# Four cross-attention layers on eight cores: layer 1's q products ahead of its attention, transposes of maxima one step later, identity products in two waits

## The chip, the cores and the metric

The kernel runs as one program on the eight cores of one Trainium2 chip. Each core has TensorE (PE, matrix products), VectorE (DVE), ScalarE (ACT), GpSimd (POOL) and SyncE (SP, which here issues transfers). The metric is the device time of the slowest core in microseconds, as a median over runs. The program has no step in which the cores wait for each other: two cores share a batch entry, and each computes its half of the output.

## What is computed

Four layers follow each other on a hidden state x of 4 x 512 x 512 and a context of the same size, in fp32. Layers 0, 2 and 3 have 16 heads of 32, layer 1 has 32 heads of 16 over 8 key/value heads and an additive mask. The core of the reference, biases and reshapes left out:

```python
# layer 0
x0 = x + attend(layer_norm(x) @ q_w, ctx @ k_w, ctx @ v_w) @ cproj_w
x0 = x0 + gelu(layer_norm(x0) @ fc_w) @ proj_w
# layer 1: grouped heads
scores = einsum('bkgld,bksd->bkgls', q, k) * scale + mask
x1 = layer_norm(einsum('bkgls,bksd->bkgld', softmax(scores), v) @ Wo + x0)
# layer 2
x2 = x1 + tanh(gate) * (attend(x1 @ Wq.T, layer_norm(ctx) @ Wk.T, layer_norm(ctx) @ Wv.T) @ Wo.T)
# layer 3: queries from x2, keys and values from ctx and x2 (1024 keys, key mask), scores / 32
h = concatenate([ctx, x2])
a = attend(x2 @ q_w, (h @ kv_w)[..., 0], (h @ kv_w)[..., 1]) @ out_w + x2
out = gelu(rmsnorm(a) @ mlp_w1) @ mlp_w2 + x2
```

`attend` is softmax of q k^T, times v, over 16 heads.

## The kernel before

**Number format.** A product of fp32 operands is three products of high and low parts (`split_product`, L1005 to L1007: high x high, high x low, low x high), over four chunks of 128 rows of the contraction, so 12 matmuls of 512 columns give one tile. Weights arrive as 1 MB each (L737, issued by ACT) and are split in four quarters: ACT makes the high part (L1320), DVE or POOL the low part (L741).

**Attention.** Queries and keys go to PE as stacked high and low parts (`qs`, `ks`), brought in place by SP's transfers (L851, L855). A softmax needs the maximum of each query's scores first. So every score is computed twice: once with queries on partitions, for the maximum (`emax`, L1113, before the attention, in the four score banks, read by DVE at L1529, L1533, L1537; `max`, L1123, during the attention, in one of two ring banks, read by DVE at L1547 and L1550), and once with keys on partitions, for use (`score`, L1154, with the maxima as further rows of the contraction). When the last pair of a unit (four heads in layers 0, 2 and 3; in layer 1 a group of heads) has been reduced, `maxT` (L1134) transposes the maxima through a ring bank, DVE splits them (L1562, L1563) and SP carries them to the stacks. ACT takes the exponential (L1358) of a score of 1024 columns into `pt`; in layer 1 it first copies the mask into the score bank (L1264). PE multiplies by v (`pv`, L1184 in layer 1, L1205 and L1207 elsewhere).

**Layer 1** has 8 such units of 4 groups; a group is two scores and one pv step. q products exist four times, each for two units.

**Order.** One list, `STEPS`, holds all steps in the order in which they were written out, and every engine goes through it and issues its own share of each step. A wait of one engine on another is a semaphore. `layer_steps` makes the list of a layer: `in_parts` cuts the products named in `WOVEN` in quarters (`part`) and puts an `early` piece behind each quarter beyond the first `FIRST` ones; `EARLY` says how many pairs are reduced early; the remaining ones, from `late`, are handed out to the groups of the attention by the counts of `FILL`. `Q1_AT` puts q2 and q3 of layer 1 among them, at places 30 and 65. `with_splits` then places each weight's load behind the last use of the slot that it takes, and its four splits some microseconds (by a table of estimated PE times) ahead of its first use. `PARTS_OF` says which buffers the halves of a q or k product wait in before POOL has made the low part (L932), `STACKS_AT` at which step SP moves them.

**Around the rest of the change.** At the start of layer 0, and in layer 3 between attention and MLP, a norm (DVE statistics, POOL's power L921, DVE L1439) is followed by four steps of PE transposes `xT` (L1069). `biased` is POOL's x + bias of the MLP's last addition (L964). ACT's gelu is L1380; DVE splits its result at L1502 and L1503 for the down products (L1246 to L1248, into the score banks). L1518 is DVE's evacuation of a v product.

## Time and profile before

| | us |
|---|---|
| median of 3 runs | 774.68 |
| lowest, highest of them | 772.53, 797.24 |
| the profiled execution | 780.77 |
| its span on the slowest core (core 6); the others 766.7 to 775.5 | 778.6 |
| PE busy / DVE / ACT / POOL | 88% / 56% / 48% / 21% |
| share of PE in the chain that ended last | 59% |

Busy times are read with care: matmuls are pipelined, and a busy PE may be at its lower clock. The profile lists, over the span in 40 slices, the granted clock of PE in tenths: 9 or 10 in most, 7 at some 270 to 290 us, at 370 to 400 us and near 730 us. In what follows a window's row has the five engines' busy time in the order PE, weight loads, DVE, ACT, POOL.

### The profile page before, as it was taken

What the parts mean: (1) busy time and instruction counts of PE and PEld (TensorE: products, weight loads), DVE (VectorE), ACT (ScalarE), POOL (GpSimd) and SP (SyncE); (2) the same over time, 40 slices, a digit from 0 to 9 for tenths busy, and PEclk for the clock granted to TensorE, in tenths of its full rate; (3) what the DMA queues carried; (4) which work ended last, traced back from release to release, by engine and by line L of the source; (5) the groups of instructions that cost most, each with busy time, mean ns of one, the idle gap of its engine ahead of it and who ended that gap; (6) DMA issues with size and microseconds to landing.
All of it is one profiled execution on the core that took longest, in us unless ns stands there. A gap on an engine that the chain in (4) does not pass through costs nothing.

```text
span 778.6 us, 10158 instructions; the slowest of 8 cores (766.7 to 778.6 us)
## 1 busy us (share of the span) xinstructions
PE 682.1 (88%) x3648; PEld 433.6 (56%) x3648; DVE 434.4 (56%) x820; ACT 376.2 (48%) x507; POOL 160.9 (21%) x140
## 2 busy tenths in 40 slices
PE   6778999899999878888788889879998889897798
PEld 4555334778888643333333466634357666554787
DVE  4757662568541376676664364936424833753663
ACT  5503664052431436777977424256625125752541
POOL 2303421112003700010321012736102111310100
PEclk9889999899999969999977999989999999999799
DMA  8396000483333610011100133770006636100440
GB/s 264 69 222 188 31 2 1 121 231 109 108 109 110 174 50 7 2 56 57 53 2 2 33 88 87 164 218 2 2 2 160 153 106 200 27 3 0 172 152 28
DMA packets 38479, 69.35 MB, mean 89 GB/s; under 512 B 3358, under 2 KB 6111, under 8 KB 38432
## 3 DMA queue, kind: packets, MB, share of 16 engines
q1 hardware_dynamic: 23120, 38.83, 19.9%
q10 hardware_dynamic: 15312, 29.89, 11.8%
q8 instruction: 31, 0.51, 0.3%
q14 instruction: 16, 0.13, 0.1%
HBM read 40.75 MB, written 0.52 MB: 53 GB/s over the span
## 4 chain that ended last, share of the span: by engine, by line
PE 59%; DVE 18%; DMA 9%; ACT 6%; issue 5%; POOL 1%; SPq 1%; ACTq 0%; DVEq 0%; POOLq 0%
PE bank L1005 8%; PE bank L1007 7%; PE bank L1006 7%; PE score_banks L1154 6%; PE bank L1123 5%; PE bank L1205 5%; DVE mcol L1533 5%; PE bank L1207 4%; PE bank L1184 3%; ACT pt L1358 3%; PE score_banks L1246 3%; PE score_banks L1248 3%; PE score_banks L1247 3%; DVE bank L1547 2%; DMA w<-in_down 2%
## 5 line engine op out<-in xcount | busy, mean ns | idle before, releaser
L1358 ACT ACTIVATE pt<-score_banks 128x1024 f32<-128x1024 f32 x160 | 159.6, 1019 | 96.0 <-PE score_banks L1154 80.7
L1547 DVE CUSTOM_DVE_ANT_0 bank<-bank,wide 128x512 f32<-128x512 f32 x108 | 73.4, 708 | 32.1 <-PE bank L1123 31.6
L1550 DVE TENSOR_REDUCE mcol<-bank 128x1 f32<-128x512 f32 x96 | 64.6, 686 | 47.5 <-PE bank L1123 46.8
L1320 ACT ACTIVATE w_high<-w 128x512 fp32r<-128x512 f32 (+1 forms) x116 | 67.1, 615 | 37.8 <-DMA w<-in_o 11.3
L1005 PE MATMUL bank<-x_high,w_high 128*128 128x512 f32 (+1 forms) x208 | 77.4, 372 | 3.8 <-ACT denT L1380 1.1
L1006 PE MATMUL bank<-x_high,w_low 128*128 128x512 f32 (+1 forms) x208 | 75.0, 361 | 0.0
L1007 PE MATMUL bank<-x_low,w_high 128*128 128x512 f32 (+1 forms) x208 | 74.8, 360 | 0.0
L741 POOL TENSOR_TENSOR w_low<-w,w_high 128x512 fp32r<-128x512 f32 (+1 forms) x44 | 53.6, 1234 | 80.1 <-ACT w_high L1320 79.8
L1533 DVE TENSOR_REDUCE mcol<-score_banks 128x2 f32<-128x1024 f32 x48 | 56.5, 1223 | 23.9 <-PE score_banks L1113 23.9
L932 POOL TENSOR_TENSOR part_full<-part_full,part_high 128x512 fp32r<-128x512 f32 (+1 forms) x21 | 26.5, 1263 | 175.8 <-ACT part_high L1340 175.8
L741 DVE TENSOR_TENSOR w_low<-w,w_high 128x512 fp32r<-128x512 f32 x72 | 53.1, 766 | 16.3 <-ACT w_high L1320 16.1
L1264 ACT ACTIVATE score_banks<-mask_raw 128x1024 f32<-128x1024 f32 x48 | 49.3, 1028 | 18.7 <-DVE mcol L1529 17.2
L1123 PE MATMUL bank<-ks 64*128 64x512 f32 x108 | 47.1, 493 | 12.3 <-DVE mcol L1547 10.6
L1205 PE MATMUL bank<-pt,v 128*32 128x512 f32 (+1 forms) x512 | 55.4, 504 | 1.4 <-ACT pt L1358 0.7
L1154 PE MATMUL score_banks<-qs,ks 99*128 99x512 f32 (+1 forms) x192 | 51.2, 373 | 5.8 <-ACT pt L1358 4.4
L1578 DVE STREAM_TRANSPOSE denT<-bank 128x512 f32<-128x512 f32 (+1 forms) x20 | 13.3, 663 | 74.9 <-PE bank L1207 50.2
L1207 PE MATMUL bank<-pt,ones 128*32 128x512 f32 (+1 forms) x512 | 53.9, 493 | 0.0
L1005 PEld LDWEIGHTS bank<-x_high,w_high 128*128 128x128 f32 x208 | 41.6, 200 | 14.3 <-issue 2.8
L1123 PEld LDWEIGHTS bank<-ks 64*128 64x128 f32 x108 | 19.4, 198 | 52.6 <-issue 52.2
L1154 PE MATMUL score_banks<-ks 64*128 64x512 f32 x128 | 40.1, 508 | 9.1 <-ACT score_banks L1264 5.0
L1006 PEld LDWEIGHTS bank<-x_high,w_low 128*128 128x128 f32 x208 | 41.7, 201 | 5.1
L1007 PEld LDWEIGHTS bank<-x_low,w_high 128*128 128x128 f32 x208 | 41.5, 199 | 5.4
(171 smaller groups left out, 1252.3 us busy)
## 6 DMA issues: line engine op xcount, KB each, us to landing
w<-in_up ACTq DMA_DIRECT2D x7, 1024.0 KB, 6.2
ks<-part_high SPq DMA_DIRECT2D x24, 256.0 KB, 4.3
w<-in_down ACTq DMA_DIRECT2D x6, 1024.0 KB, 5.3
ks<-pt SPq DMA_DIRECT2D x18, 256.0 KB, 4.0
w<-in_o ACTq DMA_DIRECT2D x4, 1024.0 KB, 8.9
qs<-part_high SPq DMA_DIRECT2D x14, 256.0 KB, 4.3
ks<-part_full SPq DMA_DIRECT2D x12, 256.0 KB, 4.5
w<-in_q ACTq DMA_DIRECT2D x3, 1024.0 KB, 6.9
```

Of the source, the lines that this page charges most:

```text
L741: return engine.tensor_tensor(low, whole, high.bitcast(F32), ALU.subtract)
L1005: nc.tensor.matmul(o, high, m_high, start=(c == 0), stop=False)
L1006: nc.tensor.matmul(o, low, m_high, start=False, stop=False)
L1007: last = nc.tensor.matmul(o, high, m_low, start=False, stop=(c == NC - 1))
L1123: nc.tensor.matmul(o[:, :], q_head(g, j)[rows, t * P:(t + 1) * P], k_of(g, h, kh)[rows, :], start=True, stop=True).then_inc(ring_full[Fals ...
L1154: last = nc.tensor.matmul(o, k_of(g, kt // NT, kh)[rows, kt % NT * P:(kt % NT + 1) * P], q_head(g, j)[rows, 0:L.queries], start=n != 1 or ...
L1205: nc.tensor.matmul(num[rows, 0:L.queries], v_at(n, kt)[:, f0:f0 + 32], p_, start=kt == 0, stop=kt == L.kt - 1)
L1207: last = nc.tensor.matmul(den[rows, 0:L.queries], ones[:, :], p_, start=kt == 0, stop=kt == L.kt - 1)
L1320: nc.scalar.activation(high_of[SLOT[i]][:, c, 0:width(i)], weight_slot(i)[:, c, :], ACT.Copy).then_inc(w_high_done, 1)
L1358: nc.scalar.activation(pt[:, i % PTB], score_banks[:, 2 * (i % 2):2 * (i % 2) + 2, :], ACT.Exp, scale=L.scale).then_inc(exp_done, 1)
L1533: nc.vector.tensor_reduce(mcol[:, g % 2, h, L.qt * j + t:L.qt * j + t + 2], early_bank(e), AX.X, ALU.max).then_inc(emax_done, 1)
L1547: nc.vector.tensor_tensor_reduce(bank[:, :], bank[:, :], wide[:, 0, t, :], 1.0, LOWEST, ALU.add, ALU.max, col).then_inc(free_of(step), 1)
```

## The change

Five things, of which the diff shows the core (the functions' other lines stay).

1. `closes` of a unit is put behind the next pair, not behind the unit's own last one; where a unit's last pair is the last early one, `maxT` comes first among the late steps (for it the first count of `FILL` goes up by one in layers 0, 2 and 3, and layer 3's `K3_AT` places by one).
2. Layer 1: q2 and q3 join the woven products ahead of the attention, between v3 and v1 (v2, which was behind them, is woven too); 12 pairs are early instead of 10; none of the 32 groups has a q product. The two new tiles wait in chunks 2 and 3 of `at` and `at_high`, and SP stacks q2 and q3 at the end of units 1 and 3.
3. With that, `with_splits` puts the loads of weights 16 and 17 (layer 2's k and v) at the first unit of layer 1's attention, and their eight splits there, where they were in units 4 and 5.
4. `warm`: 14 products of the identity with four copies of it, 512 columns each, into the bank `num` ahead of layer 0's first transposes, and 24 ahead of those of layer 3's MLP.
5. `biased` of the MLP goes behind up1, in layer 0 behind the norm of layer 2's context too.

```diff
-         "q0 q1 v3 v1",
+         "q0 q1 v3 q2 q3 v1 v2",
...
-FIRST = (15, 15, 12, 20)
-EARLY = (16, 10, 16, 16)
+FIRST = (15, 12, 12, 20)
+EARLY = (16, 12, 16, 16)
...
-Q1_AT = (30, 65)
...
-        (6, 5, 4, 5, 4, 5, 4, 5, 4, 4, 4, 5, 4, 5, 4, 5, 4, 4, 4, 5, 4, 4, 4, 5, 4, 4, 2, 0, 0, 0, 0, 0),
+        (4, 4, 4, 4, 4, 4, 4, 4, 4, 4, 4, 4, 4, 4, 4, 4, 4, 4, 5, 4, 4, 4, 5, 4, 4, 4, 5, 0, 0, 0, 0, 0),
...
     def early(count):
-        return [[("emax", n, *p)] + closes(*p) for p in pairs[:count]]
+        out, closing = [], []
+        for p in pairs[:count]:
+            out.append([("emax", n, *p)] + closing)
+            closing = closes(*p)
+        return out
 
     def late(count):
-        out = []
+        out = closes(*pairs[count - 1])
...
-        steps += [k(2), ("stats", 0, "x"), ("norm", 0, "x"), k(3)] + [("xT", 0, "z", c) for c in range(NC)] + [("keys",)]
+        steps += [k(2), ("stats", 0, "x"), ("norm", 0, "x"), k(3), ("warm", 14)] + [("xT", 0, "z", c) for c in range(NC)] + [("keys",)]
...
-        first_unit = len([p for p in pairs if p[0] == 0])
-        steps += in_parts(woven, early(done)[:first_unit], FIRST[n])
-        steps += [s for piece in early(done)[first_unit:] for s in piece]
-        steps += [("part", v(2, 3), c) for c in range(NC - 1)] + [v(2, 3)]
+        steps += in_parts(woven, early(done), FIRST[n])
...
-        steps += [("norm", n, "mid")]
+        steps += [("norm", n, "mid")] + ([("warm", 24)] if n == 3 else [])
...
-        steps += [("xT", n, "mid", c) for c in range(NC)] + [("biased", n, "down")]
+        steps += [("xT", n, "mid", c) for c in range(NC)]
...
-            if n == 0 and name == "up1":
-                steps.append(("norm", 2, "ctx"))
+            if name == "up1":
+                steps += ([("norm", 2, "ctx")] if n == 0 else []) + [("biased", n, "down")]
...
-PARTS_OF = ((0, 1, 2, 3, 4, 5), (0, 1), (0, 1, 4), (0, 1, 2, 3, 4, 5))
+PARTS_OF = ((0, 1, 2, 3, 4, 5), (0, 1, 0, 6, 7), (0, 1, 4), (0, 1, 2, 3, 4, 5))
...
-             ("q", 0, 2): (("q", 0, 2), ("k", 0, 3, 0))}
+             ("q", 0, 2): (("q", 0, 2), ("k", 0, 3, 0)),
+             ("q", 1, 2): (), ("heads", 1, 1): (("q", 1, 2),), ("q", 1, 3): (), ("heads", 1, 3): (("q", 1, 3),)}
...
+        parts += [(at[:, c, :], at_high[:, c, :].bitcast(F32)) for c in (2, 3)]
...
+                ident_4 = ident_r.rearrange("p (o s) -> p o s", o=1).broadcast_to([P, NC, P])
...
+                    if kind == "warm":
+
+                        pe.wait_ge(gate_set, 1)
+                        for _ in range(step[1]):
+                            nc.tensor.matmul(num[:, :], ident_r[:, :], ident_4, start=True, stop=True)
```

PE's order in layer 0, before, at the end of the first unit (the eighth pair, L1113, then maxT, then the next quarter of q3):

```order
L1113 MATMUL score_banks<-ks,qs 128x512 x2
L1005 MATMUL bank<-x_high,w_high 128x512
L1006 MATMUL bank<-x_high,w_low 128x512
L1007 MATMUL bank<-x_low,w_high 128x512
L1113 MATMUL score_banks<-ks,qs 128x512 x2
L1134 MATMUL bank<-ident,mcol 16x128
L1005 MATMUL bank<-x_high,w_high 128x512
L1006 MATMUL bank<-x_high,w_low 128x512
L1007 MATMUL bank<-x_low,w_high 128x512
L1113 MATMUL score_banks<-ks,qs 128x512 x2
```

and after (the lines are 3 to 8 higher; L1121 is the pair, L1142 maxT):

```order
L1121 MATMUL score_banks<-ks,qs 128x512 x2
L1008 MATMUL bank<-x_high,w_high 128x512
L1009 MATMUL bank<-x_high,w_low 128x512
L1010 MATMUL bank<-x_low,w_high 128x512
L1121 MATMUL score_banks<-ks,qs 128x512 x2
L1142 MATMUL bank<-ident,mcol 16x128
L1008 MATMUL bank<-w_high,ctx_high 128x512
L1009 MATMUL bank<-w_high,ctx_low 128x512
L1010 MATMUL bank<-w_low,ctx_high 128x512
L1121 MATMUL score_banks<-ks,qs 128x512 x2
```

The eighth pair is the first row of the piece after; a ninth stands behind it, and maxT behind that one.

PE's order in layer 3 at the end of the second unit, before:

```order
L1113 MATMUL score_banks<-ks,qs 128x512 x2
L1005 MATMUL bank<-ctx_high,w_high 128x512
L1006 MATMUL bank<-ctx_high,w_low 128x512
L1007 MATMUL bank<-ctx_low,w_high 128x512
L1113 MATMUL score_banks<-ks,qs 128x512 x2
L1134 MATMUL bank<-ident,mcol 8x128
L1005 MATMUL bank<-w_high,x_high 128x512
L1006 MATMUL bank<-w_high,x_low 128x512
L1007 MATMUL bank<-w_low,x_high 128x512
L1005 MATMUL bank<-w_high,x_high 128x512
```

and after, at the place where maxT is now (L1162 is the score, L1213 and L1215 its products with v):

```order
L1008 MATMUL bank<-w_high,x_high 128x512
L1009 MATMUL bank<-w_high,x_low 128x512
L1010 MATMUL bank<-w_low,x_high 128x512
L1008 MATMUL bank<-w_high,x_high 128x512
L1009 MATMUL bank<-w_high,x_low 128x512
L1010 MATMUL bank<-w_low,x_high 128x512
L1162 MATMUL score_banks<-qs,ks 128x256 x4
L1142 MATMUL bank<-ident,mcol 8x128
L1162 MATMUL score_banks<-qs,ks 128x256 x4
L1213 MATMUL bank<-pt,v 32x256 x4
L1215 MATMUL bank<-pt,ones 32x256 x4
```

maxT has gone past the products of v and q (48 matmuls, from `w_high,x_high` on) to behind the first score.

ACT's order at the start of layer 1's attention, before (L1264 is the mask, L1358 the exponential):

```order
L1345 ACT_TABLE_LOAD
L1345 ACTIVATE table<-minus_half 128x1
L1264 ACTIVATE score_banks<-mask_raw 128x1024 x2
L1358 ACTIVATE pt<-score_banks 128x1024
L737 DMA w<-in_v 128x4x512
L1358 ACTIVATE pt<-score_banks 128x1024
L1264 ACTIVATE score_banks<-mask_raw 128x1024
L1358 ACTIVATE pt<-score_banks 128x1024
L1264 ACTIVATE score_banks<-mask_raw 128x1024
L1358 ACTIVATE pt<-score_banks 128x1024 x2
```

and after, where both come with the lines L1272 and L1366, and L1328 is the split of a weight:

```order
L1353 ACTIVATE table<-minus_half 128x1
L1272 ACTIVATE score_banks<-mask_raw 128x1024 x2
L1366 ACTIVATE pt<-score_banks 128x1024
L739 DMA w<-in_k 128x4x512
L739 DMA w<-in_v 128x4x512
L1366 ACTIVATE pt<-score_banks 128x1024
L1272 ACTIVATE score_banks<-mask_raw 128x1024
L1328 ACTIVATE w_high<-w 128x512
L1366 ACTIVATE pt<-score_banks 128x1024
L1272 ACTIVATE score_banks<-mask_raw 128x1024
L1366 ACTIVATE pt<-score_banks 128x1024
L1328 ACTIVATE w_high<-w 128x512
```

The two loads stand at the first exponential; the first split comes one exponential and one mask behind them.

POOL's order in layer 0's MLP, before (`x<-x,row_a` is `biased`, the second `rstd` belongs to the norm of the context):

```order
L932 TENSOR_TENSOR part_full<-part_full,part_high 128x512
L964 TENSOR_TENSOR x<-x,row_a 128x512 x4
L921 TENSOR_TENSOR rstd<-var,minus_half 128x4
L976 TENSOR_TENSOR mask_low<-mask_raw,mask_high 128x1024
L741 TENSOR_TENSOR w_low<-w,w_high 128x512 x9
```

and after:

```order
L934 TENSOR_TENSOR part_full<-part_full,part_high 128x512
L923 TENSOR_TENSOR rstd<-var,minus_half 128x4
L966 TENSOR_TENSOR x<-x,row_a 128x512 x4
L978 TENSOR_TENSOR mask_low<-mask_raw,mask_high 128x1024
L743 TENSOR_TENSOR w_low<-w,w_high 128x512 x9
```

The four additions have changed places with the norm's power.

## Rows read from the trace of the kernel before

**Rows 1.** Busy time in a dense stretch; columns: engine busy (xcount), clock, DMA share, GB/s

```profile
220.00:240.00 20.00, 20.00 (x87) 16.58 (x86) 8.69 (x15) 7.03 (x12) 1.30 (x1) 0.96 0.30 105
```

**Rows 2.** Waits of PE: line, waited for, us in total, times, longest

```profile
PE bank L1069 <- DVEq L1442: 11.2, 2, 6.9
...
PE bank L1134 <- DVE mcol L1533: 5.3, 4, 1.3
...
PE bank L1134 <- DVE mcol L1537: 4.7, 2, 2.3
```

**Rows 3.** Timeline (start, us, engine line), layer 0's early maxima: DVE and PE

```profile
53.36 3.53 DVE L1533 TENSOR_REDUCE mcol<-score_banks 128x2 f32<-128x1024 f32 x3 [0.40 <-PE score_banks L1113]
...
58.43 4.72 DVE L1533 TENSOR_REDUCE mcol<-score_banks 128x2 f32<-128x1024 f32 x4 [0.58 <-PE score_banks L1113]
...
68.88 0.28 PE L1134 MATMUL bank<-ident,mcol 128*16 128x128 f32 x1 [1.32 <-DVE mcol L1533]
...
69.70 1.09 PE L1154 MATMUL score_banks<-qs,ks 99*128 99x512 f32 x4
```

**Rows 4.** Timeline of layer 3's early maxima, and busy time at 627 to 631

```profile
614.26 0.38 PE L1134 MATMUL bank<-ident,mcol 128*8 128x128 f32 x1 [2.33 <-DVE mcol L1537]
...
616.16 1.22 DVE L1533 TENSOR_REDUCE mcol<-score_banks 128x2 f32<-128x1024 f32 x1 [0.90 <-PE score_banks L1113]
...
626.72 0.27 PE L1134 MATMUL bank<-ident,mcol 128*8 128x128 f32 x1 [2.34 <-DVE mcol L1537]
...
627.00:631.00 4.00, 4.00 (x12) 3.12 (x12) 0.56 (x2) 0.00 (x0) 0.00 (x0) 0.61 0.76 164
```

**Rows 5.** Timeline of layer 1 ahead of its attention: SyncE's queue, DVE, ACT

```profile
264.37 0.53 SPq L855 DMA_DIRECT2D ks<-part_full  x1
...
270.07 0.69 DVE L1529 CUSTOM_DVE_ANT_0 score_banks<-score_banks,wide 128x512 f32<-128x512 f32 x1
...
284.49 1.97 ACT L1264 ACTIVATE score_banks<-mask_raw 128x1024 f32<-128x1024 f32 x2 [17.22 <-DVE mcol L1529]
287.64 1.02 ACT L1358 ACTIVATE pt<-score_banks 128x1024 f32<-128x1024 f32 x1 [1.18 <-PE score_banks L1154]
```

**Rows 6.** Timeline of PE, groups of products with v (L1184) of layer 1

```profile
308.41 1.06 PE L1184 MATMUL bank<-pt,vone 128*32 128x512 f32 x8
...
328.38 1.06 PE L1184 MATMUL bank<-pt,vone 128*32 128x512 f32 x8
...
347.19 1.07 PE L1184 MATMUL bank<-pt,vone 128*32 128x512 f32 x8
...
385.56 1.94 PE L1184 MATMUL bank<-pt,vone 128*32 128x512 f32 x8
...
393.01 1.94 PE L1184 MATMUL bank<-pt,vone 128*32 128x512 f32 x8
...
407.09 1.94 PE L1184 MATMUL bank<-pt,vone 128*32 128x512 f32 x8
```

**Rows 7.** Weight loads: issue to landing of v's, and of all of L737

```profile
w<-in_v ACTq DMA_DIRECT2D x3, 1024.0 KB, 5.5
...
DMA to landing us min/median/max: 4.0/7.0/15.8
```

**Rows 8.** Timeline of DVE, POOL and PE in layer 0's MLP

```profile
171.80 0.69 DVE L1503 TENSOR_TENSOR hid_low<-rden,hid_high 128x512 fp32r<-128x512 f32 x1
...
172.47 6.58 POOL L964 TENSOR_TENSOR x<-x,row_a 128x512 f32<-128x512 f32 x4 [24.58 <-DMA row_a<-in_L_xattn_proj_b]
...
176.25 1.66 DVE L1503 TENSOR_TENSOR hid_low<-denT,hid_high 128x512 fp32r<-128x512 f32 x1
...
190.86 2.30 DVE L1439 TENSOR_SCALAR v<-v,mv,rstd 128x512 f32<-128x512 f32 x4 [1.13 <-POOL rstd L921]
...
195.07 0.39 PE L1006 MATMUL bank<-x_high,w_low 128*128 128x512 f32 x1
```

**Rows 9.** Chain that ended last, in order of time, in layer 3's MLP

```profile
723.08 8.91 DMA w_raw<-in_up
```

More of the change, by code:

```diff
@@ L117 @@
 WOVEN = ("q0 q1 v0 q2 v1 q3 v2 v3",
-         "q0 q1 v3 v1",
+         "q0 q1 v3 q2 q3 v1 v2",
          "q0 k1 q2 q1 k2 k3 q3",
          "k0b q0 v4 k1 q1 k1b k2b q2 k2 v5 v6 q3 v7")
-FIRST = (15, 15, 12, 20)
-EARLY = (16, 10, 16, 16)
-Q1_AT = (30, 65)
+FIRST = (15, 12, 12, 20)
+EARLY = (16, 12, 16, 16)
 K3_AT = (3, 5)
-FILL = ((3, 3, 4, 3, 4, 4, 2, 3, 4, 4, 0, 0, 0, 0, 0, 0),
[3 rows of a table removed]
+FILL = ((4, 3, 4, 3, 4, 4, 2, 3, 4, 4, 0, 0, 0, 0, 0, 0),
[3 rows of a table added]
 def turns_between(turns, products):
@@ L208, in layer_steps @@
     fill = late(done)
-    for place, step in {1: [(Q1_AT[0], q(2)), (Q1_AT[1], q(3))], 3: [(K3_AT[0], k(3)), (K3_AT[1], k(3, 1))]}.get(n, []):
+    for place, step in {3: [(K3_AT[0] + 1, k(3)), (K3_AT[1] + 1, k(3, 1))]}.get(n, []):
         fill.insert(place, step)
@@ L506, in build @@
         hi_done, lo_done = sem("hi_done"), sem("lo_done")
-        split_stacked = [sem(f"split_stacked{i}") for i in range(2 + PTB)]
+        split_stacked = [sem(f"split_stacked{i}") for i in range(4 + PTB)]
         krows_in, rows1_in = sem("krows_in"), sem("rows1_in")
@@ L1047, in _ @@
                     kind, n = step[0], step[1] if len(step) > 1 else None
-                    L = LAYERS[n] if n in (0, 1, 2, 3) and kind not in ("split", "load") else None
-                    if kind in ("xT", "aT"):
+                    L = LAYERS[n] if n in (0, 1, 2, 3) and kind not in ("split", "load", "warm") else None
+                    if kind == "warm":
+                        pe.wait_ge(gate_set, 1)
+                        for _ in range(step[1]):
+                            nc.tensor.matmul(num[:, :], ident_r[:, :], ident_4, start=True, stop=True)
+                    elif kind in ("xT", "aT"):
                         if kind == "xT":
```

4 rows, old and new, of the table FILL are left out of this document.

## The prediction

> **What bounds the kernel now.** I read the page first, then the list of waits of TensorE (PE), then the timelines of single engines where those waits lie. The profiled execution took 780.77 us, of them 778.6 in the span of the slowest core; the median of the three runs shown is 774.68 us. So the differences that I work out are taken off 774.68, and what stands outside the span (2.2 us) is left alone. PE is busy 88% of the span and sets most of the end. In dense stretches it issues 87 products of 512 columns in 20 us, 0.23 us each [rows 1]. What can be won is where it stands still or runs at the lower clock. The change touches four such places.
>
> First, the transposes of the unit maxima (maxT, L1134). In the list of waits PE stands before them 5.3 us in four waits for the reduction L1533 (layers 0 and 2) and 4.7 us in two for L1537 (layer 3) [rows 2]. Second, layer 1's early maxima, where VectorE (DVE) sets the pace. Third, layer 1's attention, from 287.64 on. Fourth, PE's two waits for a norm ahead of its transposes L1069, 11.2 us together, the longer 6.9 [rows 2].
>
> **The change part by part.**
>
> *maxT one step later.* In layer 0 PE reaches maxT behind the eighth early pair, waits some 1.3 us, and only then does the product part and the next pair. Three reductions of DVE end at 56.89, the next starts at 58.43 [rows 3]. Now the ninth pair is issued ahead of maxT. DVE goes on at 56.89 and does the two small operations of maxT (about 0.6 us, part of the same gap) behind it: 58.43 - 56.89 - 0.6 = 0.9 us won. The same pattern stands in layer 2's first unit: 0.9. At the second unit of layer 0 the wait of 1.32 us ended at 68.88 and the scores came at 69.70 [rows 3]; now they need only the last reduction (about 68.85): 0.85. In layer 2 the scores followed maxT at once, so 0.1.
>
> In layer 3 a combination of the columns (L1537) comes in between: PE stands 2.33 us, and DVE's next reduction starts only at 616.16 [rows 4]. Afterwards it starts when DVE has done the combination, 614.2, and the two small operations follow: 616.16 - 614.2 - 0.6 = 1.4, plus 0.3 for DVE's next gap: 1.7. Behind the second unit PE stands 2.34 us, then runs its products for v and q with only 12 matmuls in 4.00 us at a granted 0.61 [rows 4]; at 0.23 us each they would take 2.8. Now those products follow the last pair at once, and maxT comes behind the first score: 2.5 us, the wait and the start of the stream. The lower clock cost another 4.00 - 12 x 0.23 = 1.2 us; I count about half, 0.7, since the clock may fall elsewhere. Sum of the part: 0.9 + 0.85 + 0.9 + 0.1 + 1.7 + 2.5 + 0.7 = **-7.6 us**. Nothing waits longer for it: the rows of maxima are first needed some groups later.
>
> *Layer 1, ahead of attention.* Before, DVE's loop over ten early pairs ran from 270.07 to 284.46, some 1.30 us for each pair; the exponential of the first score started at 287.64, behind the last product of v [rows 5]. Now q2, q3 and v1 are split in quarters of 0.69 us (three matmuls) between twelve pairs. Pair 0 comes three quarters earlier (2.05 us), but needs q0's stack, whose last transfer was issued at 264.37 [rows 5]; with about 3 us for it (an estimate) DVE starts near 268.2. Twelve pairs (15.6), one evacuation of v (0.65) and maxT (0.62) end at 285.1. The masks (0.98 each) are placed by 286.1, and the first exponential starts near 286.8: **-0.8 us**, with two q products and two pairs more behind it (bounds 0 and -1.5). The q products cost PE 12 x 0.23 = 2.8 us each; what hides them is DVE's pace. Uncovered they would be 5.5 us.
>
> *Layer 1's attention.* I take the start of each unit's fourth group of products with v (L1184); a unit has eight scores and four such groups. Unit 1, which holds q2, took 19.97 us, unit 2 18.81, units 3 to 5 together 59.90, 19.97 each [rows 6]. In unit 3 stands q3; in units 4 and 5 ScalarE (ACT) also splits eight quarters of weights 16 and 17, and there eight matmuls of L1184 take 1.94 us instead of 1.06, the lower clock [rows 6]. Without q and without those splits I give the five units 18.6 each (near unit 2): 98.68 - 93.0 = **-5.7 us**. Unit 6 gets three more late maxima (10 before, 13 now) of 0.23 to 0.46 us: **+0.9**.
>
> Unit 0 loses four of 20 late steps but gets the splits, and a new wait: ACT issues the loads of weights 16 and 17 at its first exponential and reaches the first split behind the second exponential and one mask, 3.0 us later. Such loads (L737) land after 4.0 us at the least, 7.0 in the median and 15.8 at the most, those of v after 5.5 [rows 7]. So ACT stands 2 to 2.5 us. Queued behind it are the exponential of score 2 and the mask of score 4, on which PE waits with all that follows. ACT's work up to the eighth exponential is 13 operations of 0.98, five splits of some 0.58 and that wait: 17.9 us. PE needs about as long, so the unit ends at 18.0. Before it took 308.41 - 287.64 = 20.8 [rows 5, 6]: **-2.8 us** (bounds: 0 with a late load, -4).
>
> *x plus bias of layer 0 (GpSimd, POOL) later.* Before, POOL's four additions ran from 172.47 for 6.58 us; DVE's operation L1503 beside them went from 0.69 to 1.66 us [rows 8], but PE did not wait. Now they start behind the norm of the context, at about 190.9, beside DVE's four normalisations (2.30 us from 190.86) and the splits of up2's weight behind them, whose first quarter PE reads at 195.07 [rows 8]. DVE has 2.44 us and a split of 0.63 to do till then; at 0.69 / 1.66 = 0.42 of its pace for 6.6 us it has done 2.8 of these 3.1 at 197.5, the rest by 197.8: PE stands 2.6 to 2.7 us, **+2.6 us** (bounds 0 and 3.5). The Trainium skill, "SBUF — State Buffer", section "SBUF: two separate sides", says the pair of ports that both engines share is an exclusive lock and the loser fully blocks. By that rule DVE gets one operation through for each of POOL's, the four normalisations by 197.5 and the split at 198.1, and the term would be 3.0. The same addition in layer 3 has nothing of POOL's between its old and its new place: 0.
>
> *Identity products.* 14 products take 14 x 0.23 = 3.2 us of a wait of 4.3 (11.2 - 6.9), 24 take 5.5 of 6.9 [rows 1, 2]. Both end before the transposes can start. Behind layer 3's wait the path goes over the load of an up weight issued at 723.08, which took 8.91 us [rows 9]; what PE wins ahead of it, it would wait longer for it. **-0.2 us** for quicker first transposes (bounds: -2.5, eleven products of 0.23 at the full clock, if the path did go over PE; +4.1 if the 24 ran at twice 0.23 us each). The Trainium skill, "TensorE: Matmul & The Clock Gate", Part 4, says transposes do not count as PE's activity for the full clock. By it only the products keep it up, and the term is again near 0.
>
> Sum: -7.6 - 0.8 - 5.7 + 0.9 - 2.8 + 2.6 - 0.2 = -13.6, so 774.7 - 13.6 = **761 us**.
>
> **The rivals.**
> B, more gain: the denser work keeps PE at 2.4 GHz through layer 1, its units take 17.6 (-5.0), and the bias addition stays hidden (-2.6): 753. For it: the group from 385.56 to 393.01 took 7.45 us against 4.99, a quarter of 19.97, and shows the lower clock [rows 6]. Against: that stretch is paced by ACT, whose other work stays. Chance 0.20.
> C, layer 1's attention is set by the order of scores, maxima and ACT, not by PE's load: its 5.7 - 0.9 + 2.8 = 7.6 us do not come, 769. For it: a q product of 2.8 us lengthened its unit by only 1.2 (19.97 against 18.81) [rows 6]. Chance 0.16.
> E, the load lands late (15.8 as the slowest [rows 7]): ACT and PE stand about 10 us more in unit 0: 771. Chance 0.06.
> D, the other side: with q gone from the attention and every group cut to four late steps, PE falls to 1.2 GHz in more groups, at 7.45 - 4.99 = 2.5 us each. Six such groups more, of the 32, take the whole gain (776), twelve give 791; slower by 2% begins at twelve. Against: q's products were in two groups only. Chance 0.04 for six, 0.04 for twelve.
> That the change does nothing at all is excluded by the order of the instructions.
>
> **How the numbers follow.** The forecast has 0.50, with a range of its own of 757 to 766. A difference of 2% (15.5 us, below 759.2) is about what a measurement of this kernel can tell from no change. Faster: B and a good third of the forecast, 0.38. Slower: 0.04. Within: 0.58. The range 752 to 771 takes in B, the forecast, C and most of E.
>
> **What the new profile would show.** Right: PE's waits before maxT for L1533 and L1537 near 4 us in all instead of 10; the first score of layer 3 some 5 us nearer to its first early pair; the first exponential of layer 1 under 19 us after DVE's first early pair; units 1 to 5 at 18 to 19 us; a wait of ACT of 2 us at the first split of weight 16; a PE wait of 2 to 3 us in layer 0's up2; transposes of layer 3 at a granted 1.00 but up1 no earlier. Wrong: units of layer 1 at 20 us with a granted clock below 0.9, or a late load.

## The result, and the profile after

The changed kernel takes 781.33 us (median of 14 runs, 777.74 to 786.53); the kernel before, in the same series, 777.43 us (14 runs, 772.53 to 836.91). The ratio is 1.0057, 95% interval 1.0035 to 1.0078: slower by 4.4 us, where I had forecast 761 in a range of 752 to 771. Here and in all that follows a time is the median of all runs, while a ratio compares only runs in which no half of the cores was held back at a lower clock, so that it can differ from the ratio of the medians (with maxT alone and with the identity products alone it rests on three runs each).

The page of the changed kernel, its span and its granted clock (in tenths, 40 slices of 19.5 us):

```profile
span 779.3 us, 10232 instructions; the slowest of 8 cores (764.7 to 779.3 us)
...
PEclk9998999889999998987777799998999999999999
```

and the same line before:

```profile
PEclk9889999899999969999977999989999999999799
```

The five 7s are the 19th to 23rd slice, that is 350 to 450 us: units 3 to 6 of layer 1's attention. Before, that stretch held 9s and two 7s. The 7 near 730 us is gone, and one 8 stands at 60 to 80 us.

The waits of PE, after (lines are up to 8 higher: L1142 is maxT, L1131 the late maximum, L1162 the score, L1077 the transposes behind a norm; behind each the total in us, how often, and the longest):

```profile
PE bank L1131 <- DVE mcol L1555: 9.0, 15, 2.2
...
PE bank L1142 <- DVE mcol L1555: 5.5, 6, 1.2
...
PE score_banks L1162 <- DMA ks<-nm_lo: 4.2, 6, 1.3
PE score_banks L1162 <- DMA qs<-nm_lo: 3.1, 3, 1.9
...
PE bank L1077 <- DVEq L1450: 2.5, 2, 1.4
...
PE bank L1142 <- DVE mcol L1541: 0.3, 1, 0.3
```

and three of them before (L1134 is maxT, L1154 the score):

```profile
PE bank L1134 <- DVE mcol L1547: 3.5, 5, 0.8
PE score_banks L1154 <- DMA ks<-nm_lo: 3.0, 5, 1.6
...
PE score_banks L1154 <- DMA qs<-nm_lo: 1.3, 2, 0.9
```

What the change aimed at did go: the waits of [rows 2] at maxT for the early reductions, 5.3 and 4.7 us, are 0.3 us now, those for the norms 2.5 instead of 11.2. But another wait at the same maxT, for the late reduction, stands at 5.5 us in six (3.5 in five before), and the scores wait 7.3 us for the transfers of the rows of maxima (`nm_lo`), 3.0 + 1.3 before.

Where the time went is seen best by stages. The table is worked out from the timelines of all eight cores: each number is the mean over the cores of the time between two exponentials that both kernels execute in the same order (the first and the last of a layer).

| stage (mean of 8 cores, us) | before | after | difference | recorded sum |
|---|---|---|---|---|
| start to layer 0's first exponential | 70.7 | 68.5 | -2.2 | -1.75 |
| layer 0's attention | 57.7 | 61.6 | +3.9 | 0 |
| its end to layer 1's first exponential | 158.4 | 159.3 | +0.9 | +1.8 |
| layer 1's attention | 149.5 | 151.8 | +2.3 | -7.6 |
| to the end of layer 2's attention | 127.8 | 128.5 | +0.7 | -1.0 |
| to layer 3's first exponential | 68.2 | 63.6 | -4.6 | -4.9 |
| layer 3's attention and MLP | 139.5 | 138.8 | -0.7 | -0.2 |
| sum | 771.8 | 772.1 | +0.3 | -13.6 |

On the mean core of these two profiles nothing is won. 14 us are missing against the sum, 10 of them in layer 1's attention and 4 in layer 0's.

One number of the table flatters the change: the 158.4. In the profile before, between 166 and 274 us, PE was granted 0.81 for 15 us on cores 0 to 3 and for 32 to 41 us on cores 4 to 7; in the profile after it never was. Here are cores 0 and 4 of the kernel before, in the same stretch of layer 0's MLP (the clock is the number behind POOL's):

```profile
225.00:235.00 10.00, 10.00 (x45) 8.27 (x44) 4.65 (x8) 4.09 (x7) 1.29 (x1) 1.00 0.27 105
225.00:235.00 10.00, 10.00 (x40) 8.31 (x39) 4.64 (x8) 3.41 (x7) 1.28 (x1) 0.82 0.33 105
```

In the later run with maxT and the identity products alone, which has no 0.81, the stage takes 154.9 us. Against that the change costs 4.4 us here, not 0.9, and the table would end at +3.8 instead of +0.3, close to the 4.4 us of the ratio.

Layer 1's attention in detail. Its units (from exponential to exponential, eight each, mean of the eight cores; in brackets the time at a granted 0.50, that is at 1.2 GHz):

| unit, us (at 0.50) | 0 | 1 | 2 | 3 | 4 | 5 | 6 |
|---|---|---|---|---|---|---|---|
| before | 18.1 (3) | 21.1 (3) | 18.6 (2) | 21.6 (5) | 19.0 (1) | 19.2 (6) | 18.8 (4) |
| after | 19.1 (7) | 19.2 (5) | 18.4 (3) | 19.5 (7) | 21.1 (10) | 20.8 (10) | 20.8 (11) |

Units 1 and 3, which no longer hold a q product, did gain 2 us each. Units 4 to 6, which had none, lost 5.7 us, with half of their time on the 1.2 GHz level.

Two steps of the recorded working can be read in single rows. The timeline of ACT at the start of layer 1's attention, after:

```profile
291.17 0.38 ACTq L739 DMA_DIRECT2D w<-in_k  x1
...
291.59 0.52 ACTq L739 DMA_DIRECT2D w<-in_v  x1
...
296.57 0.63 ACT L1328 ACTIVATE w_high<-w 128x512 fp32r<-128x512 f32 x1 [2.22 <-DMA w<-in_k]
```

ACT stands 2.22 us for the load (2 to 2.5 were given). And the timeline of POOL, DVE and PE around the norm of the context, after:

```profile
194.83 5.54 POOL L966 TENSOR_TENSOR x<-x,row_a 128x512 f32<-128x512 f32 x4
194.90 5.76 DVE L1447 TENSOR_SCALAR v<-v,mv,rstd 128x512 f32<-128x512 f32 x4 [1.12 <-POOL rstd L923]
200.81 2.50 DVE L743 TENSOR_TENSOR w_low<-w,w_high 128x512 fp32r<-128x512 f32 x4
...
201.55 0.50 PE L1008 MATMUL bank<-x_high,w_high 128*128 128x512 f32 x1 [2.60 <-DVE w_low L743]
```

The four normalisations take 5.76 us beside POOL's four additions, against 2.30 alone [rows 8], and PE stands 2.60 us for the first split: the term was 2.6. The Trainium skill, "SBUF — State Buffer", section "SBUF: two separate sides", has an exclusive lock there, held for the whole instruction. Four operations of DVE in 5.76 us beside four of POOL in 5.54, one for one, agree with it.

### The profile page after: what moved, and what is told of

It is laid out like the page before. It is cut to its first block, busy times and chain, and to the rows that moved or that the text cites. A ratio compares the mean times of both kernels' runs of the same rounds, so it can differ in the third digit from the quotient of the medians.

```text
span 779.3 us, 10232 instructions; the slowest of 8 cores (764.7 to 779.3 us)
## 1 busy us (share of the span) xinstructions
PE 693.7 (89%) x3686; PEld 435.0 (56%) x3686; DVE 432.1 (55%) x820; ACT 376.9 (48%) x507; POOL 160.2 (21%) x140
## 3 DMA queue, kind: packets, MB, share of 16 engines
q1 hardware_dynamic: 23120, 38.83, 19.9%
## 4 chain that ended last, share of the span: by engine, by line
PE 56%; DVE 14%; issue 11%; DMA 8%; ACT 6%; POOL 2%; SPq 1%; ACTq 0%; DVEq 0%; POOLq 0%
PE bank L1008 7%; PE score_banks L1162 7%; PE bank L1009 6%; PE bank L1010 6%; PE bank L1213 5%; PE bank L1131 5%; PE bank L1215 5%; PE bank L1192 3%; ACT pt L1366 3%; PE score_banks L1254 2%; PE score_banks L1256 2%; PE score_banks L1255 2%; PE score_banks L1121 2%; DVE bank L1555 2%; DVE w_low L743 2%
## 5 line engine op out<-in xcount | busy, mean ns | idle before, releaser
L1366 ACT ACTIVATE pt<-score_banks 128x1024 f32<-128x1024 f32 x160 | 160.0, 1020 | 103.7 <-PE score_banks L1162 88.0
L1555 DVE CUSTOM_DVE_ANT_0 bank<-bank,wide 128x512 f32<-128x512 f32 x104 | 70.6, 710 | 35.5 <-PE bank L1131 35.0
L1328 ACT ACTIVATE w_high<-w 128x512 fp32r<-128x512 f32 (+1 forms) x116 | 67.2, 616 | 39.8 <-DMA w<-in_down 11.9
L1162 PE MATMUL score_banks<-qs,ks 99*128 99x512 f32 (+1 forms) x192 | 52.4, 379 | 10.0 <-ACT pt L1366 5.5
L743 DVE TENSOR_TENSOR w_low<-w,w_high 128x512 fp32r<-128x512 f32 x72 | 50.2, 725 | 18.3 <-ACT w_high L1328 18.0
L1213 PE MATMUL bank<-pt,v 128*32 128x512 f32 (+1 forms) x512 | 56.4, 513 | 1.3 <-ACT pt L1366 0.6
L1131 PE MATMUL bank<-ks 64*128 64x512 f32 x104 | 47.4, 518 | 9.2 <-DVE mcol L1555 9.0
L1215 PE MATMUL bank<-pt,ones 128*32 128x512 f32 (+1 forms) x512 | 55.2, 503 | 0.0
L1272 ACT ACTIVATE score_banks<-mask_raw 128x1024 f32<-128x1024 f32 x48 | 49.3, 1028 | 7.1 <-DVE mcol L1537 5.7
L1162 PE MATMUL score_banks<-ks 64*128 64x512 f32 x128 | 42.8, 546 | 10.5 <-ACT score_banks L1272 6.2
L1131 PEld LDWEIGHTS bank<-ks 64*128 64x128 f32 x104 | 19.9, 209 | 51.9 <-issue 51.3
L1162 PEld LDWEIGHTS score_banks<-qs,ks 99*128 99x128 f32 x192 | 33.6, 197 | 25.1 <-ACT pt L1366 13.0
L934 POOL TENSOR_TENSOR part_full<-part_full,part_high 128x512 fp32r<-128x512 f32 (+1 forms) x19 | 23.9, 1259 | 101.6 <-ACT part_high L1348 101.6
L1192 PE MATMUL bank<-pt,vone 128*32 128x512 f32 x256 | 43.8, 764 | 0.4 <-ACT pt L1366 0.4
```

Source lines behind the costliest of these rows:

```text
L743: return engine.tensor_tensor(low, whole, high.bitcast(F32), ALU.subtract)
L1131: nc.tensor.matmul(o[:, :], q_head(g, j)[rows, t * P:(t + 1) * P], k_of(g, h, kh)[rows, :], start=True, stop=True).then_inc(ring_full[Fals ...
L1162: last = nc.tensor.matmul(o, k_of(g, kt // NT, kh)[rows, kt % NT * P:(kt % NT + 1) * P], q_head(g, j)[rows, 0:L.queries], start=n != 1 or ...
L1192: last = nc.tensor.matmul((num, den)[u % 2][32 * j:32 * j + 32, :], vone[:, kt, u // 2, u % 2 * 32:u % 2 * 32 + 32], pt[:, (i + j % 2) % P ...
L1213: nc.tensor.matmul(num[rows, 0:L.queries], v_at(n, kt)[:, f0:f0 + 32], p_, start=kt == 0, stop=kt == L.kt - 1)
L1215: last = nc.tensor.matmul(den[rows, 0:L.queries], ones[:, :], p_, start=kt == 0, stop=kt == L.kt - 1)
```

## The experiments

All ran in three series on further chips, each beside the kernel before: 792.38 us in the first, 779.20 in the second, 777.23 in the third. In the first series' profiles some cores show a granted 0.81 for long stretches of layer 0, in all four kernels, so stages are compared from layer 1's attention on there.

### Each part alone

**The later maxT alone.** `early`, `late` and the three first counts of `FILL` of the change, on the kernel before:

```diff
-        return [[("emax", n, *p)] + closes(*p) for p in pairs[:count]]
+            out.append([("emax", n, *p)] + closing)
+            closing = closes(*p)
```

> The kernel before with the later maxT alone (layers 0, 2, 3). Recorded sum: -7.6 us. Clock theory (the transferred work is real, but where PE's standing still is taken out ahead of a stretch that ACT paces, the chip grants the lower clock there and takes it back): layer 3 keeps its gain of 4 to 5 us ahead of its first score, layer 0's first exponential comes 1 to 2.5 us earlier and the first groups behind it lose that again, in all -3 to -5 us. Rival, the identity products bring layer 0's low stretches at 44 and 70 us: then those are missing here, layer 0 keeps its gain, and the whole is -6 to -8 us.

Measured: 790.19 us, ratio 0.9881 (0.9845 to 0.9917), that is -9.4 us: more than either theory gave. Layer 3's first exponential comes 4.4 us nearer to layer 2's last (68.2 to 63.8). Layer 0's first exponential came 2.2 us earlier. Its attention took 63.9 us instead of 57.7, with 5.5 us at 0.50 and 32 at 0.81, so this profile can't settle layer 0. The rival, that the identity products bring the low stretch there, is weakened all the same: they are not in this kernel, and 5.5 us at 0.50 are there (0.4 before).

**The q products alone**, with all that goes with them:

```diff
-         "q0 q1 v3 v1",
+         "q0 q1 v3 q2 q3 v1 v2",
...
-FIRST = (15, 15, 12, 20)
-EARLY = (16, 10, 16, 16)
+FIRST = (15, 12, 12, 20)
+EARLY = (16, 12, 16, 16)
```

> The kernel before with layer 1's q2 and q3 ahead of its attention alone (with its fill of four late steps a group, 12 early pairs, and the loads and splits of weights 16 and 17 in the first units). Recorded sum: -8.4 us (-0.8 ahead, -7.6 in the attention). Clock theory: units 1 to 3 gain some 4 us together, units 4 to 6 take 20.5 to 21.5 us each with half of their time at 1.2 GHz and give back 5 to 6, unit 0 gives 1: in all +1 to +3 us. Rival, the later maxT makes those units slow by another phase of the late steps: then units 4 to 6 are at 19 us here and the whole is -4 to -8 us.

Measured: 795.18 us, ratio 1.0028 (1.0011 to 1.0045). Units 4 to 6 took 21.1, 20.9 and 20.8 us, 10 to 10.5 of each at 0.50: the changed kernel's to 0.1 us. Moving maxT one step later is not their cause; the rival falls. This run has the two parts together, q products ahead and the loads and splits in the first units, with the even counts. Busy times of those three units on the slowest core, in thirds (PE, weight loads, DVE, ACT, POOL, then the clock):

```profile
378.00:399.00 21.00, 17.84 (x75) 6.84 (x73) 14.26 (x38) 14.26 (x15) 2.56 (x2) 0.74 0.18 52
399.00:420.00 21.00, 17.87 (x77) 6.79 (x75) 13.01 (x36) 14.86 (x16) 0.00 (x0) 0.74 0.01 2
420.00:441.00 21.00, 17.63 (x78) 6.25 (x78) 13.39 (x36) 14.79 (x16) 2.55 (x2) 0.74 0.01 2
```

The same 0.74 stands three times: half of each stretch is at the low level.

**The identity products alone** (the two `warm` steps).

> The kernel before with the identity products alone, 14 ahead of layer 0's first transposes, 24 ahead of layer 3's MLP transposes. Recorded sum: -0.2 us. Clock theory: the low stretches behind the two waits (9 us on the mean core in layer 0, 11 in layer 3's MLP) shrink by half or more, which gives 0 to -2.5 us, mostly in the MLP. Rival, the products only shift the low stretch behind them: it is as long as before and the time is 0 to +1 us.

Measured: 791.28 us, ratio 0.9882 (0.9800 to 0.9963), -9.3 us, more than any expectation, with a wide interval. In layer 3's MLP the low stretch shrinks from 10.9 to 6.0 us on the mean core and the stage from 71.0 to 69.8; that is the 1 to 2 us of the clock theory, not the 9 of the ratio.

**The later x + bias alone.**

```diff
-        steps += [("xT", n, "mid", c) for c in range(NC)] + [("biased", n, "down")]
+        steps += [("xT", n, "mid", c) for c in range(NC)]
...
+                steps += ([("norm", 2, "ctx")] if n == 0 else []) + [("biased", n, "down")]
```

> The kernel before with the later x + bias alone. Recorded sum: +2.6 us, in a wait of PE of 2 to 3 us for the split of up2's weight in layer 0 and 2.9 us between the norm of the context and the gelu of up2. Rival, that is given back before layer 1, since the time behind it waits for something else: then the gelu of up2 is late but layer 1's first exponential is not, and the whole is 0 to +1 us.

Measured: 797.91 us, ratio 1.0048 (1.0007 to 1.0089), that is +3.8 us. In profiles that hold no 0.81 the time from the norm's power to up2's gelu tells it without disturbance: 7.2 us in two kernels with the addition at its early place, 10.6 in the changed kernel and 10.8 to 11.0 in three others with the later one. (The kernel before has 7.2 to 7.3 on its cores 0 to 3 and 7.9 to 8.4 on cores 4 to 7, which are at 0.81.)

### What lowers the clock in units 4 to 6

The timeline of PE in unit 5 of the changed kernel, the waits alone and what followed:

```profile
404.99 0.37 PE L1142 MATMUL bank<-ident,mcol 128*16 128x128 f32 x1 [1.16 <-DVE mcol L1555]
405.30 1.94 PE L1192 MATMUL bank<-pt,vone 128*32 128x512 f32 x8
...
408.35 1.22 PE L1162 MATMUL score_banks<-ks 64*128 64x512 f32 x3 [0.40 <-DMA ks<-nm_lo]
...
410.52 0.76 PE L1131 MATMUL bank<-ks 64*128 64x512 f32 x1 [0.51 <-DVE mcol L1555]
```

PE stands 1.16 us at maxT, right behind the unit's last two maxima, and the eight products with v behind it are at the low level already (1.94 us; 1.06 at the full clock). The same comes 20.7 us later, at 425.65. The clock falls inside this wait:

```profile
401.00:404.50 3.50, 2.50 (x12) 1.02 (x8) 3.19 (x11) 3.44 (x4) 0.00 (x0) 1.00 0.00 0
404.50:412.00 7.50, 6.09 (x21) 1.90 (x25) 3.80 (x12) 4.92 (x6) 0.00 (x0) 0.50 0.01 2
```

On seven of the eight cores it falls within 0.8 us of maxT in each of units 4 to 6; core 4 has its low stretches some 2 us behind maxT or at other places.

The lists of steps say how maxT came to stand there. A unit has 17 late steps and its four groups take 16 of them, so with 12 early pairs and four late steps in every group maxT slips by one place from unit to unit: it opens the third group in unit 0, stands between that group's scores in unit 1, behind both in unit 2, and closes the group, right ahead of the products with v, from unit 3 on. Three later groups have five steps, which stops the slip there. In the kernel before it stood in every unit either ahead of the third group's first score (units 1 and 3) or between its two scores.

**maxT moved on, to the fourth group's start.** The changed kernel with other counts for units 3 to 6:

```diff
-        (4, 4, 4, 4, 4, 4, 4, 4, 4, 4, 4, 4, 4, 4, 4, 4, 4, 4, 5, 4, 4, 4, 5, 4, 4, 4, 5, 0, 0, 0, 0, 0),
+        (4, 4, 4, 4, 4, 4, 4, 4, 4, 4, 4, 4, 4, 4, 3, 5, 4, 4, 4, 5, 4, 4, 4, 5, 4, 4, 4, 1, 0, 0, 0, 0),
```

> The changed kernel with the fill counts of layer 1's units 3 to 6 alone moved, so that each unit's maxT opens a group, ahead of a score, and no longer closes one behind its last two maxima, just ahead of the products with v. Theory T (PE stands at that closing maxT for the last reduction, in each unit at the same place, and this tips the clock): units 4 to 6 come back from 20.8 to 19 to 19.5 us with under 5 us each at 1.2 GHz, against the changed kernel's 10; against the kernel before the whole is 0.99 to 1.00. Theory E (it is the even fill of four late steps a group, not the place of maxT): units 4 to 6 stay at 20.5 to 21 us with 10 us low. My recorded sum would have had 18.6.

Measured: 784.58 us, ratio 1.0084 (1.0048 to 1.0119). Units 4 to 6: 21.5, 22.5, 22.5 us, 8 to 12 of them at 0.50. Both theories missed: it got slower. PE's timeline says why:

```profile
407.73 0.27 PE L1142 MATMUL bank<-ident,mcol 128*16 128x128 f32 x1 [0.17 <-DVE mcol L1555]
410.96 0.79 PE L1162 MATMUL score_banks<-ks 64*128 64x512 f32 x2 [2.96 <-DMA ks<-nm_lo]
```

The wait at maxT went from 1.16 to 0.17 us as meant, but the next unit's first score then stood 2.96 us for the transfer of the maxima's rows. The edit had swapped one wait for a longer one. It did not test what it was meant to. It shows something else: the low stretch moved with the wait. On this core (core 2) the clock is 1.00 through maxT and 0.50 from within the wait of the score on:

```profile
404.00:409.00 5.00, 3.49 (x21) 1.27 (x17) 3.87 (x12) 4.91 (x6) 0.00 (x0) 1.00 0.00 0
409.50:413.00 3.50, 1.65 (x6) 0.83 (x6) 0.78 (x3) 1.20 (x2) 0.00 (x0) 0.50 0.02 5
```

**More work for PE in those units.** Each late maximum product of units 5 to 7 issued twice (the second into the same bank, with `start=True`):

```diff
+                        if n == 1 and u >= 5:
+                            nc.tensor.matmul(o[:, :], q_head(g, j)[rows, t * P:(t + 1) * P], k_of(g, h, kh)[rows, :],
+                                             start=True, stop=True)
```

> The changed kernel with each late maximum product of layer 1's units 5 to 7 issued twice into its bank (44 products more, 10.1 us of PE at 0.23 us, in units 3 to 6 of the attention). Clock theory: PE has room for them at the full clock; with them it stands still less, units 4 to 6 lose most of their 10 us at 1.2 GHz and take 18.5 to 20 us instead of 20.8. Rival, these units are bound by PE's own work: each gets 3 us longer, 23 to 24 us. Between: the clock stays up but the products cost what it gives, 20.5 to 21.5 us with under 3 us low.

Measured: 789.70 us, ratio 1.0148 (1.0120 to 1.0176). Units 4 to 6: 23.2, 24.0, 23.4 us, with 9.8, 12.2 and 9.6 at 0.50. These are 48 products more (the expectation says 44). PE issued 85 and 81 products in 21 us, against 75 to 78 in the run with the q products alone, and the clock was no better:

```profile
367.00:388.00 21.00, 20.06 (x85) 8.70 (x77) 11.89 (x32) 12.10 (x14) 1.27 (x1) 0.69 0.19 52
388.00:409.00 21.00, 18.80 (x81) 7.59 (x81) 11.51 (x33) 13.51 (x14) 1.28 (x1) 0.76 0.01 2
```

So products added at other places than the wait don't keep the clock up, and cost their own time. A lack of work in the unit as a whole does not explain the low stretch.

**The splits of weights 16 and 17 back in units 4 and 5** (and their load), in the changed kernel:

```diff
-LOADS = {(0, "o"): ("score", 0, 0, 0), (3, "k"): ("emax", 2, 1, 0, 0, 0)}
+LOADS = {(2, "k"): ("score", 1, 3, 5), (0, "o"): ("score", 0, 0, 0), (3, "k"): ("emax", 2, 1, 0, 0, 0)}
```

> The changed kernel with the load and the eight splits of weights 16 and 17 back in units 4 and 5 of layer 1's attention. Splits theory: the eight operations of ScalarE and VectorE there had set the pace of these units such that the clock stayed up, so u4 and u5 come back to 19 us while u6 stays at 20.8. Otherwise (theories T and E) u4 and u5 stay near 21 with 10 us low, and unit 0 gets shorter by the wait for the load, some 1 to 3 us.

Measured: 777.41 us, ratio 0.9995 (0.9974 to 1.0017). Units 0 and 1 took 15.5 and 17.4 us instead of 19.1 and 19.2, units 4 and 5 22.8 and 21.2, unit 6 21.5. The splits' former place does not rescue the clock; their new place costs 5.4 us in units 0 and 1, where I had a net gain of 2.8 in unit 0.

**maxT at the start of the third group.** The changed kernel with counts such that each unit's maxT opens the third group:

```diff
-        (4, 4, 4, 4, 4, 4, 4, 4, 4, 4, 4, 4, 4, 4, 4, 4, 4, 4, 5, 4, 4, 4, 5, 4, 4, 4, 5, 0, 0, 0, 0, 0),
+        (4, 4, 5, 4, 4, 4, 5, 4, 4, 4, 5, 4, 4, 4, 5, 4, 4, 4, 5, 4, 4, 4, 5, 4, 4, 4, 1, 0, 0, 0, 0, 0),
```

> The changed kernel with other fill counts in layer 1 alone: each unit's maxT opens the third group, one group ahead of where the run before moved it (that run traded PE's 1.2 us wait at maxT for one of 3.0 us of the next unit's first score for the rows of maxima). Theory W (units 4 to 6 are slow because maxT has slipped to the end of the third group by then, where PE either waits for the last reduction or for the transfer of the rows; the lower clock follows those waits): both waits go under 0.5 us, units 4 to 6 take 18.5 to 19.5 us with under 6 us at 1.2 GHz, -4 to -6 us against the changed kernel, ratio to before 0.995 to 1.00. Theory E (the evenly filled groups leave PE too little to do, wherever maxT stands): units 4 to 6 stay at 20.5 to 21 us with 10 us low.

Measured: 768.80 us, ratio 0.9893 (0.9858 to 0.9928). Units 3 to 6 took 16.5, 17.8, 16.5, 17.3 us with 0 to 1.3 at 0.50, better than theory W had it; theory E falls. Units 1 and 2, where maxT moved by one and two places only, stayed as they were (19.3 and 18.2). The whole attention: 137.5 us. Its waits, and the busy times of its slowest core:

```profile
PE bank L1142 <- DVE mcol L1555: 3.2, 6, 0.5
...
PE score_banks L1162 <- DMA qs<-nm_lo: 2.6, 2, 2.3
```

```profile
367.00:388.00 21.00, 17.89 (x93) 6.90 (x92) 16.87 (x46) 18.02 (x20) 2.54 (x2) 1.00 0.19 51
388.00:409.00 21.00, 17.46 (x90) 6.85 (x89) 17.50 (x47) 17.37 (x18) 1.26 (x1) 1.00 0.01 2
```

No score waits for `ks<-nm_lo` any more, the longest wait at maxT for a late reduction is 0.5 us, and the clock is 1.00. Behind the last maxima PE now has products with v to do before it reaches maxT. Compare the counts: PE's busy share is about the same (17.5 to 17.9 of 21 us in all of them), but it issues 93 and 90 matmuls where the changed kernel's row has 77. Here is that row, and the one of the kernel before over the same stretch, each of its slowest core:

```profile
388.00:409.00 21.00, 17.89 (x77) 6.85 (x77) 13.00 (x36) 14.62 (x15) 0.00 (x0) 0.74 0.01 2
```

```profile
388.00:409.00 21.00, 17.89 (x75) 6.99 (x72) 13.11 (x36) 16.44 (x19) 6.35 (x5) 0.74 0.01 2
```

A busy share can't be compared where the clock differs.

**The same with the splits back in units 4 and 5.**

> The same with the load and splits of weights 16 and 17 back in units 4 and 5. Units 0 to 2 as in the run with the splits back, some 15.5, 17.4 and 17.2 us. Theory W: units 3 to 6 at 18 to 20 us, the whole attention of layer 1 at 138 to 144 us against 149 before, ratio to before 0.98 to 0.99. Theory E: units 4 to 6 at 21 to 23 us, ratio 0.995 to 1.00.

Measured: 764.70 us, ratio 0.9855 (0.9812 to 0.9899). Units 0 to 6: 15.9, 16.5, 18.1, 16.7, 19.9, 18.7, 17.5 us. The two edits add: 3.9 and 2.8 us less in units 0 and 1 than with the counts alone, 2.1 and 2.2 more in units 4 and 5, where the eight splits now are. The whole attention: 135.2 us.

### Layer 0, and the best version

**maxT and the identity products, without the rest.**

> The kernel before with the later maxT and the identity products, without the q products moved and without the later x + bias. Sum of the single runs' stages: -4.5 us ahead of layer 3's scores, -1.2 in its MLP, -2 ahead of layer 0's first exponential less up to 4 in layer 0's attention if the clock falls there: -4 to -8 us, ratio 0.990 to 0.995. My recorded sum without the terms for q and bias is -7.8 us. If maxT and the identity products together are what lowers the clock in layer 0's attention, that stage is 61 us or more against 57.7 before.

Measured: 775.30 us, ratio 0.9948 (0.9913 to 0.9983), -4.1 us. Layer 0's attention took 61.3 us with 7.2 at 0.50: its low stretch is there without q and bias. Layer 0's last exponential and layer 1's first lie 154.9 us apart in it.

**The best version**: the run with both edits of layer 1, the addition back at its early place, and the later maxT in layers 1 and 3 only (the first counts of `FILL` in layers 0 and 2 go back with it).

```diff
-        return out
+        return out if n in (1, 3) else [[("emax", n, *p)] + closes(*p) for p in pairs[:count]]
...
-        out = closes(*pairs[count - 1])
+        out = closes(*pairs[count - 1]) if n in (1, 3) else []
```

> The same again, with x + bias back at its early place and the later maxT kept in layers 1 and 3 only. Against the run just above: layer 0's up to its last exponential at 128 to 129 us instead of 130 (its first exponential 2 us later, the attention 4 us shorter, since the lower clock at its first groups is gone), and 3 to 4 us less between the norm of the context and layer 1: in all -4 to -6 us. If the low stretch in layer 0's attention comes from the identity products and not from maxT, that stage stays above 61 us.

Measured: 761.52 us, ratio 0.9808 (0.9766 to 0.9850), 15.7 us less than the kernel before and 3.2 less than the run with both edits of layer 1, where 4 to 6 were expected (the two intervals overlap). Whether it is 2% faster than the kernel before is not settled, since the interval reaches to both sides of 0.98. Layer 0's attention is at 57.8 us with 0.9 at 0.50, its first exponential 3.1 us later (71.5 against 68.4), so that layer 0 up to there is 0.8 us shorter without the later maxT (129.3 against 130.1). Between layer 0's attention and layer 1 it takes 155.5 us instead of 159.2: that is what the later addition cost. The identity products are in it, so layer 0's low stretch comes from the later maxT. Busy times at layer 0's first groups, in the changed kernel and then in this version:

```profile
70.00:76.00 6.00, 5.11 (x19) 1.43 (x19) 1.35 (x2) 2.77 (x3) 2.38 (x2) 0.50 0.87 249
```

```profile
70.00:76.00 6.00, 5.05 (x27) 2.83 (x31) 3.63 (x7) 3.90 (x4) 1.87 (x2) 1.00 0.49 158
```

## Why the prediction was wrong

**maxT one step later, layer 3: right.** -4.6 us on the mean core for the 4.9 given, and 4.4 in the run with maxT alone.

**maxT, layers 0 and 2: the gain was there and was given back.** In layer 0 -2.2 us ahead of the first exponential (1.75 given), then +3.9 in the attention, whose first groups run at a granted 0.50. The run with maxT, warm and nothing else shows the loss, the one without the later maxT in layer 0 does not. In layer 2, where I gave -1.0, the stages vary by more than that among the kernels. I had written "Nothing waits longer for it", and had 0.7 us, a little over half of one low stretch's cost, as the clock's whole part in the sum.

**Layer 1 ahead of attention: missed by a little.** From up3's gelu to layer 1's first exponential the mean went from 66.6 to 65.7 us, and that looks like the -0.8 of the sum. But the whole difference lies in cores 4 to 7 of the profile before, at 0.81. Its cores 0 to 3 took 65.1 to 66.2 us, the run with maxT and the identity products 65.3, the changed kernel 65.7: +0.2 to +0.4. The q products were nearly hidden, as given, but nothing was gained.

**Layer 1's attention: the step that failed.** "Without q and without those splits I give the five units 18.6 each (near unit 2)": they took 19.2, 18.4, 19.5, 21.1 and 20.8. I took from unit 2 what a unit costs by its contents and did not follow the place of maxT through the even counts. It is a chain of reduction, maxT, split and SP's transfer, with a due time of its own: the next unit's first score. From unit 3 on maxT closed the third group; in units 4 to 6 PE stood 1.2 us for the reduction and 0.4 to 1.3 for the rows, and half of the unit ran at 1.2 GHz. With maxT at the group's start, and nothing else changed, units 1 to 5 take 19.3, 18.2, 16.5, 17.8 and 16.5 us, 88.3 together for the 93.0 given (99.0 in the changed kernel): the term was reachable, and even too small. That the place of maxT decides is shown by this run. That it does so through PE's waits and the clock is argued from where the clock falls in three kernels.

**Unit 0: a wrong subtraction.** The wait for the load was right (2.22 us), and so was the end that I gave the unit: its eighth exponential ended 17.9 us behind the first on the slowest core, as summed up. But the 20.8 that I took it from runs to the start of the fourth group of products with v. The eighth exponential of that same core had ended at 17.1 before. Like taken from like, my own working gives +0.8 or +0.9 us instead of -2.8; measured, from exponential to exponential, it was +1.0 (18.1 to 19.1). With the splits at their old place the unit took 15.5.

**x plus bias: the wait right, the cost a third too small.** The wait is 2.60 us for 2.6. From the norm's power to up2's gelu it is +3.4 us (7.2 to 10.6), and 3.7 in the stage. On the four cores that kept the full clock there it is +2.8; on the other four a stretch at 0.50 at 198 to 202 us comes on top, for which the sum had no term.

**Identity products: right in sign**, -0.7 us in layer 3's attention and MLP for -0.2.

**The rivals.** D had the effect: more groups at the low clock take the gain. Units 0 to 6 spent 29.5 us more at 0.50 than before (52.9 for 23.4), which is four groups of 7.45 us, and at its 2.5 us each they make the missing 10. But it had another cause, and that it came near the result is in part luck. I gave it 0.08 in all because I tied it to how much work PE has, and q was in two groups only. What decided was the place of maxT; the run with the doubled products shows that work alone does not help. C had a part of it: its 7.6 us of layer 1's attention did not come, and the order of the maxima mattered. But taking q out did gain, 2 us each in units 1 and 3. B's units of 17.6 us came only with maxT at the group's start (16.5 to 17.8 us), and E's late load did not come.

**What stays open.** Why the clock falls at one wait and not at another. The length of the wait does not tell: with the doubled products PE waited 0.9 us at each maxT of units 4 to 6, and the clock fell there in 10 of 24 cases; in the kernel with maxT at the group's start one score at the end of unit 6 waits 1.12 us (for ACT's mask) and the clock stays up on six of the eight cores. Which of the two waits, at maxT or for the rows, does it in the changed kernel: no run took one away without lengthening the other or shortening both. Why maxT alone and the identity products alone each gave 1.2% on one chip (three runs each) and both together 0.5% on another.

## What to carry to other kernels

When work is dealt out by counts, follow each step with a due time (a reduction, its transpose, its transfer) through the new counts, in every round and not in the first; a drift of one place per unit cost here some 10 us, where the whole sum had promised 14. Cost a removed load at what the engine does afterwards, clock included, and read the clock and the number of instructions beside the busy time. A part that wins ahead of a stretch can lose in it: sum by stages between events that both kernels share, take both ends of a difference at the same event, and look at the granted clock of both profiles before reading a stage.

## What was not expected of the hardware

PE's granted clock fell at the same place of units 4 to 6 on seven of the eight cores, for about 10 us of every 20.8, in two kernels (on six cores in the other) and on two chips. It fell for 0 to 1.3 us a unit when maxT and its 1.2 us wait had moved. 48 more products (0.23 us each at the full clock) in the same units left the low share at 10 to 12 us. Twenty-four identity products ahead of layer 3's transposes leave up1 at a granted 0.79 between 722 and 730 us:

```profile
722.00:730.00 8.00, 5.04 (x29) 4.63 (x30) 4.71 (x10) 1.91 (x4) 2.71 (x3) 0.79 0.62 182
```
